# Unread matmuls in four pauses of a period, an earlier first query and key, and constants made inside the first recurrence

## The diff under test

Three things are changed. TensorE gets `keep_clock`, which multiplies the identity by 512 columns of the expert weights into a PSUM bank that nothing reads before it is written anew: three such matmuls at the end of a recurrence, one between the turning of the second pair and the first scores of each attention chain, one and two in the last steps of each chain, and five at the end of the experts. ScalarE copies the second pair to `xT` only behind the first keys and queries of the stage (and ahead of the first values); the first pair's copy moves from the end of one stage to the begin of the next, with nothing between. VectorE makes the scaled biases and the rounded weights of the last layer inside the first recurrence, where they stood behind it.

```diff
--- before.py
+++ after.py
@@ -191,6 +191,7 @@
         MY = ps[:, 2:4, :]
         DECAYS = [ps[:, i, :] for i in (4, 5, 0)]
         MBB = ps[:, 6, :]
+        IDLE = ps[:, 0, :]
         S = [ps[:, i, :] for i in (4, 5, 0)]
         P = ps[:, 1, :]
         P_X, P_Q, P_K, P_V = (P[:, i * 128:(i + 1) * 128] for i in range(4))
@@ -258,6 +259,7 @@
 
         F_HIDDEN, F_RELU, F_OUT, F_ADD, F_SEED, F_NORM = (1, 3, 5, 7), (2, 4, 6, 8), 9, 10, 13, 13
         FIRST_KV = 13
+        TAIL_CLOCK = {2: 1, 3: 2}
         VALUES, RECIP, TURN_R, SCALE, PROJECT_O, ADD, SEED, NORM, TURN_X, NEXT = 4, 4, 5, 5, 6, 7, 8, 8, 9, 10
 
         def after_step(eng, chain, g, name, k):
@@ -395,6 +397,11 @@
                     pe.wait_ge(m_dbx, g * UNITS + n * HALVES)
                 nc.tensor.matmul(MBB, sel[:, n:n + 1].to_broadcast([PARTS * 2 * STATE, 128]), bc[:, :], start=True, stop=True).then_inc(m_bb, 1)
 
+            def keep_clock(bank, n):
+
+                for _ in range(n):
+                    nc.tensor.matmul(bank, ident, W("w1")[:, 0:TOK], start=True, stop=True)
+
             def ffn_hidden(g, f):
                 if f:
                     pe.wait_ge(q_fp8, g * FFN_TILES + f)
@@ -467,6 +474,7 @@
                             mm = nc.tensor.matmul(tiles(MOUT[p])[:, s, :], yz[:, j, t:t + 128], w_out[:, j, :],
                                                   start=(j == 0), stop=(j == HALVES - 1))
                     mm.then_inc(proj[0], 1)
+                keep_clock(IDLE, 3)
 
             def attention(chain, g, following=None):
                 steps = STEPS * len(chain)
@@ -554,6 +562,7 @@
                 project(0)
                 for p in range(1, PAIRS):
                     turn_pair(before, g, p)
+                keep_clock(IDLE, 1)
                 for k in range(NS - 1):
                     scores(k)
                 for k in range(steps + TURN_X - QUADS + 1):
@@ -578,6 +587,8 @@
                         for n in range(len(SPREAD)):
                             if SPREAD[n] == k - steps:
                                 spread_bc(following, n)
+                        if k - steps in TAIL_CLOCK:
+                            keep_clock(MS, TAIL_CLOCK[k - steps])
 
             def experts(g, following=None):
                 w1 = [W("w1_shared")[:, i * 128:(i + 1) * 128] for i in range(SHARED)] + \
@@ -631,6 +642,7 @@
                     mm.then_inc(f_o, 1)
                     if following is not None and i in DT:
                         project_dt(following, DT.index(i))
+                keep_clock(IDLE, 5)
 
             def feed_forward(g):
                 pe.wait_ge(xT_ready[4], g * SG + SG)
@@ -676,10 +688,9 @@
                     act.wait_ge(ln_logd[l], g * parts + p + 1)
                     nc.scalar.activation(y0[:, seqs], ln_log[:, seqs], ACT.Exp, scale=-0.5).then_inc(ln_seed[l], 1)
 
-            def copy_xT(l, g):
-                for p in range(PAIRS):
-                    act.wait_ge(xT_ps[l], pair_count(g, p))
-                    nc.scalar.copy(xT[:, p * PAIR * 128:(p + 1) * PAIR * 128], TURNED[p]).then_inc(xT_ready[l], PAIR)
+            def copy_xT(l, g, p):
+                act.wait_ge(xT_ps[l], pair_count(g, p))
+                nc.scalar.copy(xT[:, p * PAIR * 128:(p + 1) * PAIR * 128], TURNED[p]).then_inc(xT_ready[l], PAIR)
 
 
             def silu_x(g, j):
@@ -776,7 +787,6 @@
                 take_k("x0", 0)
                 take_v("x0", 0)
                 rstd_seed(0, g, PAIRS)
-                copy_xT(0, g)
 
             def attention(chain, g, following=None):
                 steps = STEPS * len(chain)
@@ -818,9 +828,13 @@
                     if not early:
                         take_k(a, s)
                     take_q(a, s)
+                    if i == 0:
+                        copy_xT(before, g, 1)
                     if not early:
                         take_v(a, s)
 
+                before = ATTN[chain[0]]["layer"] - 1
+                copy_xT(before, g, 0)
                 take_qkv(0)
                 for k in range(steps + TURN_X - QUADS + 1):
                     if k < steps:
@@ -864,7 +878,6 @@
                     if following is not None and i in ABS:
                         split_dt(following, ABS.index(i))
                 rstd_seed(2, g, PAIRS)
-                copy_xT(2, g)
 
             def feed_forward(g):
                 for f in range(FFN_TILES):
@@ -1004,6 +1017,16 @@
                 link(nc.vector.tensor_tensor(res[:, :, :], out_f16[:, :, :], xs[5][:, :, :], ALU.add))
                 statistics(5, res, slice(0, SG))
 
+            def fixed_tiles():
+                dve.wait_ge(const_in, 32)
+                dve.wait_ge(rest_in, 16)
+                for a, scaled in bq_scaled.items():
+                    nc.vector.tensor_scalar(scaled[:, :], W(f"{a}_bq"), ATTN[a]["scale"], None, ALU.mult)
+                nc.vector.tensor_copy(w2_fp8[:, :], W("ffn_w2"), saturate=False)
+                nc.vector.tensor_copy(b2_f16[:, :], W("ffn_b2")).then_inc(rounded, 1)
+                dve.wait_ge(rounded, 1)
+                nc.vector.tensor_copy(b2_q[:, :], b2_f16[:, :]).then_inc(fixed_ready, 1)
+
             def mamba(g, before=None):
                 first = 0 if before is None else 1
                 if before is None:
@@ -1024,6 +1047,8 @@
                 dve.wait_ge(m_h, g * UNITS + UNITS)
                 dve.wait_ge(c_in[(STATE - 1) % NCS], (g + 1) * (STATE // NCS) * 16)
                 link(nc.vector.tensor_tensor(yz[:, j, :], h[last][:, j, :], c_s[(STATE - 1) % NCS][:, :], ALU.mult))
+                if before is None:
+                    fixed_tiles()
                 dve.wait_ge(m_silu, g * 4 + 4)
                 dve.wait_ge(m_y, g * SUMS + SUMS)
                 for p in range(PAIRS):
@@ -1211,14 +1236,6 @@
                 delta_x(0, j)
             mamba(0)
             assert links[0] == FRONT_LINKS, links[0]
-            dve.wait_ge(const_in, 32)
-            dve.wait_ge(rest_in, 16)
-            for a, scaled in bq_scaled.items():
-                nc.vector.tensor_scalar(scaled[:, :], W(f"{a}_bq"), ATTN[a]["scale"], None, ALU.mult)
-            nc.vector.tensor_copy(w2_fp8[:, :], W("ffn_w2"), saturate=False)
-            nc.vector.tensor_copy(b2_f16[:, :], W("ffn_b2")).then_inc(rounded, 1)
-            dve.wait_ge(rounded, 1)
-            nc.vector.tensor_copy(b2_q[:, :], b2_f16[:, :]).then_inc(fixed_ready, 1)
             with dve.Fori(0, GROUPS - 1) as g:
                 group(g, g + 1)
                 assert links[0] == FRONT_LINKS + DVE_LINKS, links[0]
```

## What the kernel has to compute

```python
x = _layernorm(x + mamba(x))                    # selective scan, 256 channels x 16 states
x = _layernorm(x + cross_attention(x, ctx))     # 16 heads of 8, 120 context tokens of width 64   ("x0")
x = _layernorm(x + experts(x))                  # 2 shared and top 2 of 8 experts, square of relu
x = _layernorm(x + self_attention(x))           # its own output has + x once more                ("s1")
x = _layernorm(x + cross_attention(x, ctx))     #                                                 ("x1")
x = _layernorm(x + ffn(x))                      # hidden rounded to 8 bits, output to 16
```

## Baseline

| what | value |
|---|---|
| three runs | 993.75, 1001.01, 1330.22 us (median 1001.01) |
| profiled execution, its own time | 997.29 us |
| its span | 995.5 us |
| mean granted clock of TensorE | 0.894 |
| busy: TensorE, VectorE, ScalarE, GpSimd | 81%, 73%, 52%, 37% |
| chain that ended last: TensorE, VectorE, issue, ScalarE | 51%, 28%, 13%, 4% |
| TensorE waits for VectorE's normalised rows ahead of L345 | 28.5 us in 7 waits |
| granted clock 95-105 us (first x0 begins) | 0.50 |
| granted clock 332-344 us (second x0 begins) | 0.50 |

### One profiled run, no edit

How to read it: one execution, slowest core, us unless ns; L and a number is a source line. 1 busy time by engine, 2 the same in 40 slices (tenths; PEclk the granted TensorE clock), 3 DMA queues, 4 the chain that set the end, 5 groups by cost and what they waited for, 6 DMA issues and landing times.

```text
span 995.5 us, 15973 instructions
## 1 busy us (share of the span) xinstructions
PE 808.8 (81%) x4408; PEld 444.4 (45%) x4408; DVE 724.9 (73%) x1714; ACT 518.0 (52%) x2194; POOL 373.0 (37%) x263
## 2 busy tenths in 40 slices
PE   6665999799676699799776689979977769779975
PEld 2222555466332365456433345546632336455642
DVE  1998565589899474578999847458889966666781
ACT  3532664488542284378743156528864317327861
POOL 1475404333275231354165521324417534134410
PEclk9699899699998699899988879969999869889995
DMA  5221000001021000000112100000102100000000
GB/s 206 75 80 32 7 2 2 1 1 49 22 75 46 21 2 2 1 1 1 49 54 64 33 13 1 2 1 1 41 13 75 48 11 2 1 1 1 1 2 11
DMA packets 12175, 26.15 MB, mean 26 GB/s; under 512 B 1520, under 2 KB 1904, under 8 KB 11952
## 3 DMA queue, kind: packets, MB, share of 16 engines
q1 hardware_dynamic: 12080, 25.04, 7.8%
HBM read 23.86 MB, written 1.18 MB: 25 GB/s over the span
## 4 chain that ended last, share of the span: by engine, by line
PE 51%; DVE 28%; issue 13%; ACT 4%; POOL 2%; DVEq 1%; ACTq 0%; POOLq 0%
PE ps L500 13%; DVE h L996 10%; PE ps L511 6%; DVE d_bx L988 5%; PE ps L524 4%; PE ps L592 3%; PE ps L354 2%; PE ps L629 2%; PE ps L423 2%; PE ps L420 2%; PE ps L483 2%; ACT prob L792 2%; DVE prob_T L1063 2%; PE ps L422 1%; PE ps L540 1%
## 5 line engine op out<-in xcount | busy, mean ns | idle before, releaser
L792 ACT ACTIVATE prob<-ps,n_max 128x120 f32<-128x120 f32 (+1 forms) x768 | 268.9, 387 | 28.7 <-DVE n_max L1055 28.7
L1256 POOL TENSOR_TENSOR k_exp<-k_T,const_w 128x960 f32<-128x960 f32 (+1 forms) x92 | 169.9, 1867 | 263.0 <-ACT k_T L744 187.1
L500 PE MATMUL ps<-k_exp,q_T 128*128 128x480 f32 (+1 forms) x384 | 212.0, 638 | 15.7 <-ACT q_T L752 8.7
L1245 POOL TENSOR_TENSOR hc<-h,c_s 128x512 f32<-128x512 f32 x124 | 157.2, 1270 | 168.1 <-DVE h L996 167.5
L1055 DVE TENSOR_REDUCE n_max<-ps 128x4 f32<-128x480 f32 (+1 forms) x192 | 127.8, 665 | 99.1 <-PE ps L500 97.4
L792 ACT ACTIVATION_READ_ACCUMULATOR prob<-ps,n_max 128x1 f32 x768 | 176.9, 230 | 0.0
L730 ACT ACTIVATE ps<-dt,neg_a 128x508 f32<-128x508 f32 x128 | 87.7, 687 | 138.1 <-DVE h L996 137.4
L996 DVE TENSOR_TENSOR_SCAN h<-ps,d_bx 128x512 f32<-128x512 f32 x128 | 154.4, 1214 | 0.0
L432 PE MATMUL ps<-hc,const_w 128*128 128x512 f32 x248 | 133.8, 663 | 13.2 <-POOL hc L1245 13.1
L511 PEld LDWEIGHTS ps<-const_w,prob 128*120 128x120 f32 (+1 forms) x768 | 90.0, 140 | 115.5 <-ACT prob L792 66.4
L1063 DVE COPY prob_T<-ps 120x512 f32<-120x512 f32 (+1 forms) x192 | 130.8, 681 | 10.0 <-PE ps L524 4.8
(11 more groups left out here) (140 smaller groups left out, 1045.2 us busy)
## 6 DMA issues: line engine op xcount, KB each, us to landing
c_s<-c_rows SPq DMA_DIRECT2D x64, 256.0 KB, 3.2
rest_w<-rest_w_dram SPq DMA_DIRECT2D x1, 2888.0 KB, 11.5
x_pad<-x_pad_dram SPq DMA_DIRECT2D x4, 262.0 KB, 3.1
x<-x_tok_dram SPq DMA_DIRECT2D x4, 256.0 KB, 2.7
out_dram<-x SPq DMA_DIRECT2D x4, 256.0 KB, 2.1
mamba_w<-mamba_w_dram SPq DMA_DIRECT2D x1, 818.0 KB, 4.6
u<-conv_rep_dram SPq DMA_DIRECT2D x1, 512.0 KB, 5.5
ctx_T<-ctx_T_dram SPq DMA_DIRECT2D x4, 120.0 KB, 2.5
```

The costliest lines, as they stand in the source:

```text
L500: nc.tensor.matmul(S[k % NS][:, 0:HQ * keys], q_T[:, s * LEN:(s + 1) * LEN], k_exp[s % 2][:, q * HQ:(q + 1) * HQ, 0:keys], start=True, sto ...
L792: ex = nc.scalar.activation(prob[k % NP][:, h_, 0:keys], S[k % NS][:, h_ * keys:(h_ + 1) * keys], ACT.Exp, bias=n_max[k % NP][:, h_:h_ + 1 ...
L1245: nc.gpsimd.tensor_tensor(hc[i % (2 * NM)][:, :], h[n % NM][:, j, :], c_s[n % NCS][:, :], ALU.mult).then_inc(m_hc, 1)
L1256: nc.gpsimd.tensor_tensor(*masked_k(s, half, 2, ATTN[a]["keys"]), ALU.mult).then_inc(at[a, "km"], 1)
```

## Expected

Outside the recurrence TensorE and what it feeds were taken to set the pace. Gains of 37 us less 7 lost gave about 30 off 997 to 1001: 970 us predicted, 8 times in 10 between 955 and 988.

## On the chip

The edit saved 3.4% of the run time.

The changed kernel takes 962.93 us (median of 4 runs, 960.97 to 964.06) where the kernel before took 998.08 (median of 993.75, 995.15, 1001.01 and 1330.22); the ratio is 0.966, with a 95% interval of 0.9609 to 0.9711. The ratio leaves out the slow run of 1330.22 us, so it is a little nearer to 1 than the two medians are. The profiled execution took 963.56 us with a span of 961.6.

A forecast was written before the change was run, and what follows sets the result against it.

The forecast's parts named there:

- the main mechanism, TensorE's clock: Behind TensorE's pauses: added unread matmuls may keep the granted clock at 2.4 GHz; about 30 us off in all.
- Five matmuls fill the experts' pause: Behind the experts: five matmuls last 4.3 us and fill the pause to about 177.5 us, ahead of the transposes at 178.1.
- 20 us from the starts of s1: Behind the experts, 178.1 to 194 us: full clock takes 5 us off, 20 us in four groups.
- 10 us from the starts of x0: Ahead of the first attention: three unread matmuls fit the pause; 3 us back less 0.5 for the single matmul, 10 in four groups.
- The copy behind the first keys and queries, counted as its 0.37 us: Behind the experts: the copy of 0.37 us and the transposes ahead of it were included in the 5 us a group.
- 7 us lost in the tail of the first attention: Clock already full, gap already filled by convolutions: three more matmuls, 2.58 us, delay a transpose about 2.4 us in three groups.
- 6 us from the tails of the last attention: The recurrence's two first matmuls took 3.44 us at half clock; 1.5 us off in each of four, 6 us.
- 1.5 us from the constants: The constants lay between the normalised rows and the transposes, once; moving them gives 1.5 us.

## Afterwards

### Why the prediction was right, and where it was not

The prediction was 970 us (955 to 988) from 997 to 1001, with 0.70 for faster by over 2%; measured were 962.9, ratio 0.966. The direction and the main mechanism, TensorE's clock, hold. That the size came out near is in part luck: a loss of 7 us was counted that could not occur, the starts of s1, the recurrences and the constants brought less than counted, and the new order of the copies alone was worth 10.5 us, where the prediction gave it little more than the copy's 0.37 us.

**The main cause** is TensorE's clock. With all unread matmuls left out the kernel took 982.6 us, with them 962.9; put alone into the kernel before they brought it from 995.2 to 967.1. So they are worth 20 us beside the new order of the copies, and 26 without it (993.2 us with only the copies' place in the code moved). They do it by the clock: the time at half clock was 150 us with the new order alone and 68 us with the unread matmuls added to it, though TensorE then has 8 us more busy time than in the kernel before. The granted clock behind the experts fell to 0.50 at 177 us when TensorE idled from 173, and stayed at 1.00 when five matmuls that nobody reads ran in that pause. The Trainium skill, TensorE: Matmul & The Clock Gate, section "What's actually happening", says that the throttled state is the default and that activity releases it; these two traces agree.

**Five matmuls fill the experts' pause.** As forecast: they ran from 172.6 to 177.1 us, the transposes started at 177.7, and the stretch up to the first transposes of s1 kept its length.

**20 us from the starts of s1.** The stretch from the first transposes to the steady steps went from 14.0, 11.8, 14.0 and 12.9 us to 9.1, 9.1, 9.1 and 9.4: 16.0 us. The term was too large by a quarter: two groups gained the 5 us, the other two, in which the clock had come back sooner before, 2.7 and 3.5. Its cause was also put too narrowly on the five: with them alone left out the kernel took 967.4 us, only 4.5 more. The clock then fell, but was back at 186 us instead of 194. That was the new order of the copies: with no unread matmul at all it was back before 187 us too, and three of the four stretches were as long (11.1, 11.0 and 11.5 us beside 10.9, 10.5 and 10.9). Only in the last did the other unread matmuls make more of a difference (13.2 beside 10.7).

**10 us from the starts of x0.** The stretches were 15.5 us shorter in all, but the first group's 3.9 are a shift: its output projection started 3.5 us later, and with the constants put back that stretch took 17.6 us, where it took 17.4 before. The other three groups gained 11.5 us, so the size is near, and the first group's share is missing. The clock before was not at half for about ten us in each group, as the sum had it, but for 10.2, 13.7, 13.7 and 17.1. It didn't hold through the pause afterwards either: it fell in all four groups and came back sooner (6.8, 6.8, 3.4 and 3.4 us at half clock).

**The copy behind the first keys and queries, counted as its 0.37 us** with the transposes ahead of it, inside the gain of the s1 starts. This is the term mis-sized most. Alone, without an unread matmul, the new order took the kernel from 993.2 to 982.7 us. It takes 0.75 us out of a gap of 1.51 us on TensorE ahead of the first score of s1 at half clock (0.55 at full). In the first s1 the clock was then back at 188 us and not at 193 to 194, and the time at half clock fell by 17 us in all. Of the 10.5 us, 6.4 lie in the starts of s1 and 3.8 in those of x0. That the shorter gap brings the clock back is not shown: in the last group the gap was shorter too (0.85 us instead of 1.60) and the stretch no shorter (12.9 and 13.2 us). With the unread matmuls there, the order is worth 5 us (967.1 to 962.1).

**7 us lost in the tail of the first attention.** This step failed, by a misreading of the code: the statement that issues them stands inside the branch for the later chain with a group to follow, and no unread matmul runs in that tail. 49 matmuls are in the trace, none between the convolutions and the last transpose of x0, which starts 0.14 us behind the last convolution (0.15 before). The description of the change ahead of the prediction has the same error.

**6 us from the tails of the last attention.** For the same reason the later tail has unread matmuls in three groups, not four. There the two first matmuls of the recurrence went from 3.44 to 1.98 us, and recurrences two to four are 4.7 us shorter.

**1.5 us from the constants.** They did stand between the rows and the transposes: these start 0.5 us behind the first pair's rows where it was 2.4. The step failed at the new place. Inside the recurrence the two casts took 1.76 and 1.80 us instead of 0.42 and 0.21, each ending when an operation of GpSimd ended, and the first output projection came 3.5 us later. With the constants put back the kernel took 962.1 us: no difference. The Trainium skill, SBUF — State Buffer, section "SBUF: two separate sides", describes a port pair that some operations of VectorE share with GpSimd, held by one of them for a whole instruction while the other blocks; the casts' ends at 90.62 and 92.34 us beside GpSimd's at 90.3 and 92.26 agree.

The sum again, by runs: 12 us for the order (10.5 beside the kernel with only the copies' place moved), 20 us for the unread matmuls on top, 0 for the constants, about 33 in all. Why the clock came back sooner in one group than in the next with the same code was not settled. A part of the uneven starts of x0 has another cause: in the second and third groups of the changed kernel TensorE waited 1.79 and 1.93 us for the first copy to `xT`, behind an issue gap of ScalarE, where it waited 0.52 us in the first. The kernel before had that copy ahead of the gap; no run put the first copy alone back there.

### What to carry to other kernels

Look up in the trace where the granted clock falls and comes back, and price a pause by the whole stretch that then runs at half clock, not by its own length: the new order of the copies, 0.75 us less idle ahead of the first scores, came with 1.6 us less at each start of s1 on average (53.2 us for four stretches became 46.8). Unread matmuls that fit into a wait for another engine cost next to nothing: the three ahead of a recurrence held nobody up, and the kernel was 34 us shorter with 9 us more of TensorE's busy time. Count how long they run at either clock, and find in the code which iterations really issue them. Work that is moved into an idle stretch of VectorE has to be looked at beside what GpSimd does in that stretch.

### What the runs showed that was not expected

- A cast of 128x512 took 1.76 us beside a GpSimd product and 0.42 alone; one of 1x128 took 1.80 and 0.21. The small one lost as much, so the loss is the neighbour's remaining time and not a matter of size. With the constants put back a product of VectorE met the same neighbour: it took 1.23 us at 90.25, ending 0.3 us behind GpSimd's at 91.2, where it took 0.42 in the changed kernel.
- ScalarE showed 2.37 us of issue time between two instructions on either side of its loop's branch (337.5 to 339.9 us in the kernel before, second group). The third group has 2.77 us at the same place; the fourth, in front of which the loop has ended, has none. The Trainium skill, Runtime: NRT & Kernel Launch, section "Instruction fetch mechanics", says that a taken branch to code outside the prefetched pages waits for a fetch; that fits, but only the place of the gap was shown here. Moving the branch in front of a pause took the gap away from the queries and changed the time by nothing that can be measured (0.9993, 0.996 to 1.0027).
- The gains of the two parts do not add: about 10.5 and 26 us each alone, 31 together (993.2 to 962.1 us). Both act on the same stretches: the time at half clock fell by 17 us with the one, by 96 with the other and by 99 with both.
